# Weight scaling and bias splitting moved to earlier slots of VectorE's program

### What is the reference?

```python
h = layernorm(x) * (1 + ca) + sa
x = x + ga * attention(h)               # batch 8, 512 tokens, 128 channels
h = layernorm(x) * (1 + cb) + sb
# recurrence over the 8 batches, each step on all tokens:
f = sigmoid(h[b] @ wf.T + c @ uf.T + bf)
i = sigmoid(h[b] @ wi.T + c @ ui.T + bi)
g = tanh(h[b] @ wc.T + c @ uc.T + bc)
c = f * c + i * g
# in the end
x = x + gb * tanh(h @ wo.T + c @ uo.T + bo)
```

### What does the change do?

`set_state` and piece 0 of the splitting now stand at the end of slot -3, pieces 1 and 2 at the end of slot -2. The operations themselves are the same, and so are the semaphores that TensorE waits for.

```diff
@@ -715,10 +715,12 @@
                     modulation(1)
                     residual_gates()
                     masks()
-                if s == -1:
+                if s == -3:
                     set_state()
-                if 0 <= s < 3:
-                    split_biases(s)
+                    split_biases(0)
+                if s == -2:
+                    split_biases(1)
+                    split_biases(2)
             norm_apply2(2)
             invert(3)
             scale(3)
```

### What did one profiled run look like?

The page is one execution under the profiler, slowest core; times in us unless marked ns, Lnnn a source line. Parts: engine busy times, 40 slices in busy tenths (PEclk is TensorE's granted clock), DMA queues, the critical chain, the costliest instruction groups (busy, mean ns, idle before and its releaser), DMA issues.

```text
span 141.9 us, 3275 instructions; the slowest of 8 cores (137.6 to 141.9 us)
## 1 busy us (share of the span) xinstructions
PE 120.1 (85%) x1212; PEld 93.6 (66%) x1212; DVE 89.8 (63%) x352; ACT 56.7 (40%) x120; POOL 48.0 (34%) x45
## 2 busy tenths in 40 slices
PE   7398985988897978998996799999899979897880
PEld 2065663856565676696695389788687868785640
DVE  6657459168876978857968983968836250537023
ACT  2111253343212663564563365544445554520121
POOL 8491653928566175175080600500100010011000
PEclk9955599999869997799999689999999999999855
DMA  4993078939587853632732704360000000000002
GB/s 116 219 302 124 2 227 181 300 99 248 158 198 215 168 173 134 136 146 75 156 138 83 155 2 152 94 133 5 3 7 0 7 0 2 5 0 0 5 0 76
DMA packets 8145, 15.04 MB, mean 106 GB/s; under 512 B 896, under 2 KB 1600, under 8 KB 8128
## 3 DMA queue, kind: packets, MB, share of 16 engines
q1 hardware_dynamic: 7552, 13.27, 34.5%
q10 hardware_dynamic: 576, 1.55, 4.2%
HBM read 10.30 MB, written 4.46 MB: 104 GB/s over the span
## 4 chain that ended last, share of the span: by engine, by line
PE 55%; DVE 23%; DMA 12%; issue 4%; ACT 3%; SPq 1%; POOL 0%; DVEq 0%
PE psM L747 17%; PE psA L747 10%; PE psB L747 9%; PE psY L747 8%; DVE psA L506 5%; DMA Kst<-scratch 5%; DMA W<-w 4%; PE psG L894 3%; DMA scratch<-Kn 3%; PE psG L747 2%; DVE xn L609 2%; DVE bias_rest L600 2%; PE psM L757 2%; DVE Qn L495 1%; ACT Qn L362 1%
## 5 line engine op out<-in xcount | busy, mean ns | idle before, releaser
L506 DVE CUSTOM_DVE_ANT_0 psA<-psA,causal_a 128x256 f32<-128x256 f32 x64 | 35.5, 565 | 12.2 <-PE psA L747 11.6
L747 PE MATMUL psA<-Kst,Qst 96*128 96x256 f32 x64 | 27.2, 453 | 6.3 <-DVE bm L506 5.7
L380 ACT ACTIVATE P<-psB 128x512 f32<-128x512 f32 x40 | 23.8, 597 | 20.6 <-PE psB L747 20.6
L747 PE MATMUL psB<-Qst,Kst 98*128 98x256 f32 (+3 forms) x128 | 25.3, 311 | 0.0
L747 PEld LDWEIGHTS psB<-Qst,Kst 98*128 98x128 f32 x128 | 19.4, 197 | 3.1 <-issue 2.5
L294 POOL TENSOR_TENSOR Qst<-Qn,W 96x1024 fp32r<-96x1024 f32 x8 | 15.1, 1892 | 15.4 <-PE psB L747 12.5
L747 PEld LDWEIGHTS psA<-Kst,Qst 96*128 96x128 f32 x64 | 12.8, 206 | 10.5 <-DVE bm L506 8.7
L272 POOL TENSOR_TENSOR rstd<-varp,expo 128x4 f32<-128x4 f32 x8 | 8.1, 1013 | 25.4 <-DVE varp L485 25.4
L302 POOL TENSOR_TENSOR rstd<-varp,expo 128x1 f32<-128x1 f32 (+1 forms) x5 | 2.8, 569 | 40.7 <-DVE varp L552 40.7
L747 PE MATMUL psM<-share 128*128 128x384 bf16 (+2 forms) x46 | 13.9, 330 | 0.0
L747 PE MATMUL psM<-hT,WK 128*128 128x512 f32 x16 | 11.7, 825 | 1.1 <-ACT hT L340 1.1
(11 more groups left out here) (133 smaller groups left out, 192.3 us busy)
## 6 DMA issues: line engine op xcount, KB each, us to landing
Kst<-scratch SPq DMA_DIRECT2D x24, 256.0 KB, 4.2
scratch<-Kn SPq DMA_DIRECT2D x8, 512.0 KB, 4.0
X<-xk SPq DMA_DIRECT2D x8, 256.0 KB, 5.0
W<-w ACTq DMA_DIRECT2D x1, 768.0 KB, 10.3
W<-w ACTq DMA_DIRECT2D x1, 384.0 KB, 5.2
XO<-xo SPq DMA_DIRECT2D x1, 256.0 KB, 5.4
out<-XO SPq DMA_DIRECT2D x2, 128.0 KB, 1.8
W<-w ACTq DMA_DIRECT2D x1, 199.0 KB, 4.2
```

The source lines that it names most:

```text
L380: act.activation(P[b % 2][:, i], psB[:, (B_ITEMS * b + i) % 2], ACT.Exp, scale=SCALE)\
L506: dve.tensor_tensor_reduce(o, o, causal_a[:, 512 - n:512], 1.0, LOWEST, ALU.add, ALU.max, bm[:, b % 2, i:i + 1]).then_inc(S["a_reduced"], 1)
L747: return pe.matmul(o, l, r, start=start, stop=stop)
```

### How long did it take before?

| what | before |
|---|---|
| median time of 3 runs (range) | 143.31 us (142.07 to 144.12) |
| the profiled execution: its time, span | 143.76 us, 141.9 us |
| spans of the eight cores | 137.6 to 141.9 us |
| busy PE, DVE, ACT, POOL | 85%, 63%, 40%, 34% of the span |
| chain that ended last | PE 55%, DVE 23%, DMA 12%, issue 4%, ACT 3% |
| bias_rest, line 600, in that chain | 2% |
| `set_state` (start 46.74) | memset 0.11, six scalings 0.83 together, state 0.24 us |
| piece 0 (start 56.07) | 0.31 and 0.42 us |
| piece 1 (start 66.90) | 0.79, 0.42 and 0.42 us |
| piece 2 (start 78.92) | 2.35 and 0.42 us |
| granted TensorE clock, 78.90 to 82.30 | 0.51 |

### What did the forecast say?

VectorE and TensorE were taken to alternate, with VectorE pacing slot -2. Terms 1.4 + 1.0 - 1.0 - 0.1 - 0.4 = +0.9 us, of which 0.6 was taken: 143.9 us from 143.3, range 141.3 to 145.9.

### Did it help?

The edit cost 2.6% of the run time.

The changed kernel took 146.56 us (median of 4 runs, 145.65 to 146.81), the kernel before on the same chip 142.69 us (141.83 to 144.12). The ratio is 1.0264 with a 95% interval of [1.0192, 1.0336]: slower, though whether by more than 2% is not resolved. The prediction was 143.9 us with a range up to 145.9, and the time lies above it.

The account below looks back on a forecast made before the run.

Parts of the forecast that it names:

- The scalings moved to slot -3 are held by GpSimd: End of slot -3: most moved work waits for GpSimd's multiplication, ends near 31.0, first maximum 1.4 us late: +1.4 us.
- The idle gap: End of slot -3 on VectorE: 2.58 us idle, from 27.0 to 29.6; scaling plus piece 0 need 1.74 us.
- Pieces 1 and 2 in slot -2: Slot -2: they meet no GpSimd work and take 2.7 us, slack in slot -1 hides about 1.7: +1.0 us.
- Taking the scaling out of slot -1: Slot -1: removing the state and weight scalings from there was to give -1.0 us.
- Piece 0 and piece 1: Their old places: removing piece 0 has no effect, since TensorE works on; removing piece 1 gives -0.1 us.
- the 2.8 us of piece 2: Slot 2: 2.8 us in the chain of waits, but TensorE's next product could follow only about 0.4 us sooner: -0.4 us.
- 0.3 off the sum: Slot -3: some scaling may pass before GpSimd, so of the sum of +0.9 us only 0.6 was taken.
- TensorE's clock: Strongest opposite case: GpSimd holds nothing, the gap swallows the scalings, slot 2's wait goes with the half clock: about 141.3 us.

### Why was the prediction wrong?

The kernel became 3.9 us slower (142.69 to 146.56, ratio 1.0264). The main cause is that VectorE's work was moved from slots where its going saved little into slots where VectorE sets the pace. Measured as the distance from one batch to the next on cores at full clock, the two slots that received work grew by 2.0 and 2.5 us, and the slots that lost work gave back only 0.7 + 0.3 + 0.2 = 1.2. With pieces 1 and 2 of the splitting put back in slots 1 and 2 the ratio fell to 1.0076; with GpSimd's multiplication kept off the scalings instead it fell to 1.0116 (145.0 us, though the median of all ten times was 145.94); with both it was 0.9968 [0.9925, 1.0011].

The prediction's sum was +0.9 us, of which it took 0.6, and so 143.9 us from 143.3. By the same terms the distances give 2.0 + 2.5 - 0.7 - 0.3 - 0.2 = +3.3. Step by step:

- *The scalings moved to slot -3 are held by GpSimd until 29.44 us, and the first maximum starts 1.4 us late.* The mechanism was right: one of six scalings took 1.93 us beside a multiplication of 1.89, and with that multiplication made to start later the six took 1.14 us instead of 2.86. The size was short: +2.0 us. The idle gap had been read as 2.58 us on the slowest core, core 6; on the seven others it was 1.88. Core 6 had the full clock there too, but its score product waited 0.44 us for a transfer of the keys, as none of the others did: the slack was that core's own.
- *Pieces 1 and 2 in slot -2 take 2.7 us, of which slack in slot -1 hides 1.7.* This is the step that failed most. The length was right (38.70 to 41.45 on core 4), but the slack hid 0.2 us: the distance between the batches grew by 2.5 of the 2.7 us. The prediction gives no row for its 1.7. I had read core 6, where TensorE ran at a granted clock of 0.66 between 37 and 42 us: its product for the keys took 1.92 us, and VectorE had time, as the values' product started 1.37 us after the low part of the row maxima. On core 4 at full clock the same product took 1.02 us, and TensorE then waited 0.48 us for that low part. A second run bears it out: with only the splitting moved, 3.4 us in slot -2, the distance grew by 3.3 us once TensorE's clock was held.
- *Taking the scaling out of slot -1 gives 1.0.* It gave 0.7.
- *Piece 0 and piece 1 give 0 and 0.1, the 2.8 us of piece 2 give 0.4.* They gave 0, 0.3 and 0.2. That the chain of waits overstated piece 2 was right in the result, and the reason held on the six cores that had half clock there: each could have started its product about 0.4 us sooner. On the other two TensorE did wait 1.62 us for the maximum behind piece 2. The prediction did not see them, and was spared by luck: in the run with GpSimd's multiplication delayed, the three cores that kept the full clock there lost it later and were no sooner through.
- *0.3 off the sum, as some scalings would pass ahead of GpSimd.* Nothing came of it, although some scalings did run in the usual 0.2 us.
- *TensorE's clock* was in the prediction only as a way to a faster kernel. It made the kernel slower: in the longer waits of slot -1 three of eight cores lost the full clock, and with eight extra products in those waits, whose results nobody reads, the ratio fell from 1.0264 to 1.0159. How the remaining 1.6% splits between the hold and the pieces is read from the distances between batches; no run has them apart with the clock held for both.

### What carries over to other kernels?

Read slack on a core that is undisturbed in the stretch, not on the slowest one. Core 6, the slowest here, showed slack on VectorE twice that other cores do not have: 0.7 us in slot -3, where TensorE waited for a transfer, on none of the seven others; and about 1 us in slot -1, where TensorE had half clock, on none of the five at full clock. Before work is moved to an "idle" place ask for each side who waits for whom; an engine 63% busy may have no slack in the very slot. And SBUF to SBUF work like these scalings belongs where GpSimd has nothing to run: for it a gap in VectorE's timeline in which GpSimd runs a 1.89 us instruction is no gap.

### What did the runs show of the hardware?

The long subtraction of piece 2 took 2.34 or 2.35 us beside a GpSimd multiplication and 0.68 us away from it, on every core. Its neighbour in the kernel before, on core 6, where it ran from 78.92 us:

```profile
78.83 1.89 POOL L294 TENSOR_TENSOR Qst<-Qn,W 96x1024 fp32r<-96x1024 f32 x1
```

Yet the saving did not shorten the kernel. In the run with the whole change and GpSimd's multiplication delayed, two cores show why. The rows are those of core 2, then of core 6 (window, length, then busy time of TensorE, its weight loads, VectorE, ScalarE and GpSimd, granted clock, DMA share, GB/s); both cores have a span of 139.4 us:

```profile
78.00:82.00 4.00, 4.00 (x32) 2.48 (x36) 2.43 (x9) 1.38 (x4) 1.72 (x1) 0.57 0.29 65
...
120.00:128.00 8.00, 7.17 (x118) 6.46 (x116) 4.01 (x19) 2.90 (x8) 0.61 (x1) 1.00 0.01 2
```

```profile
78.00:82.00 4.00, 4.00 (x80) 3.14 (x81) 2.81 (x10) 2.21 (x6) 1.62 (x1) 1.00 0.29 60
...
120.00:128.00 8.00, 7.17 (x102) 6.35 (x101) 3.21 (x15) 1.94 (x5) 0.61 (x1) 0.79 0.00 0
```

Core 2 goes to half clock at about the freed place, from its product for the keys on (1.75 us against 1.02 on core 6): its interval of batches 6 and 7 is 13.38 us. Core 6 keeps the clock and has 11.78 us, 1.6 less; it loses the clock at 120 to 128 us instead, and ends at the same time. So do the others: the three cores of that execution with 11.8 us need 53.6 to 53.8 us from the low part of batch 7's queries to their end, the five without need 52.1. Which of the two happens differs from core to core of one execution, with the same instructions and the same waits ahead of it (1.14 and 0.73 us on core 2, 1.14 and 0.72 on core 6). The Trainium skill, "TensorE: Matmul & The Clock Gate", section "What's actually happening", says that the clock is set by how busy the engine has been recently; the trace agrees in so far as TensorE was busy for only 2.13 of the 4 us before the drop on core 2, and as extra products in the waits of slot -1 brought the full clock back there (1.00 on all eight cores from 45 to 49 us, where with only the splitting moved it was 0.50 to 0.86). Why core 6, with 2.14 us, kept its clock is not shown.
